# Where a tile's first two blocks of expert weights stand among TensorE's matmuls, in a product-key expert stage

## The chip, the cores and the metric

The program runs on one core of a Trainium2 chip. The time is device microseconds for one execution of the whole program. The kernel before takes 3343.85 us, the median of 3 runs (3343.53 to 3346.45). It has four layers one after the other; the change lies in the second half of the third one (L2, the product-key experts), which takes some 1200 us of the span, from about 1530 to 2757 us.

## The reference, cut to what matters

4096 tokens (32 x 128) of 256 features pass through the product-key layer. Per token it takes queries of the normalized input, finds the best 8 of 64 keys in each of two halves for 8 heads, combines them to the best 8 of 64 pairs, and adds up 64 experts of two 256-vectors each:

```python
q = (xn @ w_q.T).reshape(b, s, 2, NH, KD).transpose(2, 0, 1, 3, 4)
sim = jnp.einsum('pbnhd,hkpd->pbnhk', q, keys_p)
scores, idx = jax.lax.top_k(sim, K)
all_scores = (scores[0][..., :, None] + scores[1][..., None, :]).reshape(b, s, NH, K * K)
...
indices = jnp.take_along_axis(all_idx, pk, axis=-1)
wd = down[indices]
hmid = jnp.einsum('bnd,bnhkd->bnhk', inputs, wd)
hmid = jax.nn.sigmoid(sc) * jax.nn.gelu(hmid, approximate=False)
wu = up[indices]
return jnp.einsum('bnhk,bnhkd->bnd', hmid, wu)
```

## The kernel before, in words

The stage doesn't gather experts. The indices stay under 64 x 64 = 4096, so it multiplies every token with all 4096 experts and weights the products with a matrix that is zero where an expert was not picked. The 32 tiles of 128 tokens are worked in turn; two neighbouring tiles are a pair. Everything is float32 but the matrices that spread the weights (float16). In the names below, t is the tile, p the pair, b one of NB = 8 blocks of 16 tokens in a tile, and c one of 16 units of 256 experts.

TensorE's program for a tile is `tile(t)`. Before the change it holds, in this order:

- `similarity(t + 1)` (L2108): the next tile's scores against all keys, in two halves s0 and s1 of 512 columns, each in a PSUM bank of its own. It needs the normalized tile of the next turn.
- `hidden(p + 1, c)` (L2119): the product of the next pair's tokens with 256 experts, 4 matmuls. There are 16 units for a pair, 8 in each of its tiles. They use two PSUM banks in turn; ScalarE takes each one out with a Gelu (L2030). These are the expert products of the change's name. The last pair's two tiles (t = 30 and 31) have none, since there is no pair after it.
- the 8 blocks (L2149), 16 matmuls each: each multiplies two one-hot matrices, `lohot` and `hisig`, into a block's weights for all 4096 experts. A block needs three things: its PSUM bank (two banks, w0, w2, ... in the one and w1, w3, ... in the other, so block b waits until VectorE has read block b - 2), `hot_ready` (GpSimd) and `lohot_ready` (VectorE).
- the sum over the experts (L2165): 64 records of 256 columns, which start when the last two blocks have been weighed. Four matmul groups of the next tile (`picked`, L2128 and L2131) stand at step 28 of 32 of it; they turn the picked indices and their weights into columns.

A float32 matmul of the program is two records of the trace, so a half similarity is 4 records and a unit 8; a block's matmul is one record.

VectorE's program for a tile is `experts` and then `picks`. `spread(t, b)` makes two one-hot matrices, `hihot` (L2296), which GpSimd waits for, and `lohot` (L2297). `weigh(t, s, b)` (L2284) multiplies a block's weights from PSUM onto the Gelu's results. There are HOT_BUFS = 3 buffers, so `spread` runs two blocks ahead: spread 0, spread 1, read_sums (L2322), spread 2, weigh 0, spread 3, weigh 1, the maxima of half s0 (L2209), spread 4, weigh 2, spread 5, weigh 3, spread 6, weigh 4, the places in half s0 (L2215), spread 7, weigh 5, weigh 6, weigh 7, and then all of `picks(t + 1)`, which starts with half s1.

GpSimd does one thing in the stage: for each block two multiplications (L2022) from `hihot` to `hisig`, the first as soon as that `hihot` is there.

All three orders are written out by hand; engines meet only at semaphores, and each works through its own list in order.

Of the kernel before, what the change touches and what calls it, by code (L numbers as in the profile page):

```python
# [17 lines left out]
KC = D // P  # L18
# [1870 lines left out]
ECH = PK_EXPERTS // P  # L1889
PICKS = PK_HEADS * PK_TOP  # L1890
TB = 16
TP = TB // 2
HOT_BUFS = 3
# [5 lines left out]
UNITS = ECH // 2  # L1899


def product_key_experts(nc, keep, w, experts_w, x_dram):

    tag = "pk"
    with ExitStack() as ctx:
        def sb(name, shape, dt=F32):
            return ctx.enter_context(nc.sbuf_tensor(f"{tag}_{name}", shape, dt))

        def sem(name):
            return keep["semaphore"](f"{tag}_{name}")  # L1910
# [4 lines left out]
        wm = sb("wm", [P, KC, 2 * PK_HEADS * PK_KEYS])  # L1915
# [12 lines left out]
        xb = sb("xb", [P, 2, KC, P])  # L1928
# [18 lines left out]
        lohot = sb("lohot", [P, HOT_BUFS, TP, P], F16)  # L1947
        hihot = sb("hihot", [P, HOT_BUFS, TP, ECH], F16)
        hisig = sb("hisig", [P, HOT_BUFS, 2, TP, 2, ECH], F16)
# [4 lines left out]
        NB = P // TB  # L1954

        def bank(n):
            return ctx.enter_context(nc.psum_tensor(f"{tag}_ps{n}", [P, 512], F32))

        sims = Ring(f"{tag}_sims", sem, [bank(0), bank(1)], ["s0", "s1"])
# [3 lines left out]
        wts = Ring(f"{tag}_wts", sem, [bank(6), bank(7)], [f"w{b}" for b in range(NB)])  # L1963
# [9 lines left out]
        xb_ready = sem("xb_ready")  # L1973
# [3 lines left out]
        hot_ready = sem("hot_ready")  # L1977
        hihot_ready = sem("hihot_ready")
        sigs_ready = sem("sigs_ready")
        lohot_ready = sem("lohot_ready")  # L1980
# [5 lines left out]
        @block.sync  # L1986
        def _(sp):
            for g in range(GROUPS):
                at = slice(g * G * D, (g + 1) * G * D)
                sp.dma_start(x_dram[:, at], X[:, g * G:(g + 1) * G, :].rearrange("p a n -> p (a n)")).then_inc(  # L1990
                    x_stored[g], 16)
                if g == 1:
                    for dst, src in ((wq, w["wq"]), (keys, w["keys"]), (gamma[:, :], w["gamma"]),
                                     (beta[:, :], w["beta"])):
                        sp.dma_start(dst, src).then_inc(w_loaded, 16)
            for t in range(TILES):
                if t % G == 0:
                    sp.wait_ge(x_stored[t // G], 16)
                if t >= 2:
                    tail.wait_taken(sp, t - 2, "y")  # L2000
                sp.dma_start(xo[:, t % 2, :], x_dram[:, t * D:(t + 1) * D]).then_inc(xo_loaded[t % 2], 16)
# [75 lines left out]
        @block.tensor  # L2077
        def _(pe):
            for r in (sims, cols, tail, hid, wts, xt):
                r.start_empty(pe)  # L2080

            def columns(g):
                for n in range(2):
                    xt.claim(pe, g, f"xt{n}")
                    for u in (2 * n, 2 * n + 1):
                        pe.wait_ge(xn_ready, g * G + u + 1)
                        for k in range(KC):
                            at = k * D + (u % 2) * P
                            ins = pe.transpose(xt.bank(f"xt{n}")[:, at:at + P], xn[:, u, k * P:(k + 1) * P],
                                               ident[:, :])  # L2090
                    xt.filled(ins)

            def fold(k, half):
                if k == 0 and half == 0:
                    pe.wait_ge(w_loaded, 64)
                for c in range(half * PK_HEADS, (half + 1) * PK_HEADS):
                    at = (c % PK_HEADS) * PK_KEYS
                    ins = pe.matmul(ps_w[2 * k + half][:, at:at + PK_KEYS], wq[:, c, k * P:(k + 1) * P],
                                    keys[:, c, :], start=True, stop=True)
                if k == KC - 1 and half == 1:  # L2100
                    ins.then_inc(folded, 1)

            def similarity(t):
                pe.wait_ge(xb_ready, t + 1)
                for n in range(2):
                    sims.claim(pe, t, f"s{n}")
                    for k in range(KC):
                        ins = pe.matmul(sims.bank(f"s{n}")[:, :], xb[:, t % 2, k, :], wm[:, k, n * 512:(n + 1) * 512],  # L2108
                                        start=(k == 0), stop=(k == KC - 1))
                    sims.filled(ins)  # L2110

            def hidden(p, c):
                hid.claim(pe, p, f"h{c}")
                if p == 0:
                    xt.wait_taken(pe, 0, "xt0")
                for j in range(2):
                    for k in range(KC):
                        e = 2 * c + j
                        ins = pe.matmul(hid.bank(f"h{c}")[:, j * 2 * P:(j + 1) * 2 * P], downT[:, k, e * P:(e + 1) * P],  # L2119
                                        XT[:, p, k, :], start=(k == 0), stop=(k == KC - 1))  # L2120
                hid.filled(ins)

            def picked(t):
                pe.wait_ge(rows_ready, t + 1)
                for r in range(2):
                    side = cols.bank("cols")[r * PICKS:(r + 1) * PICKS, :]
                    for n in range(2):
                        pe.matmul(side[:, n * PICKS:(n + 1) * PICKS], rows[:, n, :], identh[:, r:P:2], start=True,  # L2128
                                  stop=True, skip_group_check=True)
                    for n in range(2):  # L2130
                        ins = pe.matmul(side[:, (1 + n) * P:(2 + n) * P], rows[:, 2 + n, :], sel[:, r, :],  # L2131
                                        start=True, stop=True, skip_group_check=True)
                cols.filled(ins)

            def tile(t):
                p, s = t // 2, t % 2
                more, ahead = t + 1 < TILES, p + 1 < PAIRS
                if more:
                    similarity(t + 1)
                if ahead:  # L2140
                    hidden(p + 1, s * UNITS // 2)
                for b in range(NB):
                    wts.claim(pe, t, f"w{b}")
                    pe.wait_ge(hot_ready, t * NB + b + 1)
                    pe.wait_ge(lohot_ready, t * NB + b + 1)
                    buf = b % HOT_BUFS
                    for j in range(TP):
                        for n in range(2):
                            ins = pe.matmul(wts.bank(f"w{b}")[:, j * 2 * ECH:(j + 1) * 2 * ECH],  # L2149
                                            lohot[:, buf, j, :],  # L2150
                                            hisig[:, buf, n, j, :, :].rearrange("p r c -> p (r c)"),
                                            start=(n == 0), stop=(n == 1))
                    wts.filled(ins)
                    if ahead and b % 2 == 1 and b < NB - 1:
                        for c in (b, b + 1):
                            hidden(p + 1, s * UNITS // 2 + c)
                if ahead:
                    hidden(p + 1, s * UNITS // 2 + NB - 1)
                tail.claim(pe, t, "y")
                for b in (NB - 2, NB - 1):  # L2160
                    wts.wait_taken(pe, t, f"w{b}")
                for c in range(ECH):
                    if more and c == PICKED_AT:
                        picked(t + 1)
                    ins = pe.matmul(tail.bank("y")[:, 0:D], act_h[:, p % 2, c, s * P:(s + 1) * P], up[:, c, :],  # L2165
                                    start=(c == 0), stop=(c == ECH - 1))
                tail.filled(ins)

            experts_w.wait(pe)
            for g in range(GROUPS):  # L2170
                columns(g)
                if 3 <= g < 7:
                    fold((g - 3) // 2, (g - 3) % 2)
                if g >= 1:
                    hidden(0, g - 1)
            for c in range(GROUPS - 1, GROUPS + 1):
                hidden(0, c)
            pe.wait_ge(consts, 5)
            similarity(0)
            for c in range(GROUPS + 1, UNITS):  # L2180
                hidden(0, c)
            picked(0)
            for t in range(TILES):
                tile(t)
# [594 lines left out]
```

## Time and profile before

| What | Value |
|---|---|
| Median of 3 runs | 3343.85 us |
| Span of the profiled execution | 3341.5 us, so 2.35 us below the median |
| TensorE busy over the span | 3086.9 us (92%) |
| VectorE busy over the span | 2345.8 us (70%) |
| GpSimd busy over the span | 940.4 us (28%) |
| One regular tile of the stage | 36.54 us; TensorE busy 35.79, VectorE 32.31, GpSimd 16.29 |

The profile comes from one execution. A timeline merges consecutive records of one kind into a row, with the start of the first, the time to the end of the last, and their count. Records of TensorE overlap, since matmuls are pipelined: a float32 record of 256 columns is shown 0.38 us long and the next one starts 0.22 us after it. What a piece costs is therefore the distance between the starts of two rows, not its own length. An idle time in brackets stands before the row, with what ended it. The table's third row says that TensorE is nearly always at work in the stage, and its idle time says little on what else might be shortened; where it stands still inside a tile is to be read from the timeline.

### The profile page before, as it was taken

Reading aid. Unit: us, or ns where it says so; the run is one execution under the profiler, and the core shown is the slowest. Engines: PE = TensorE matmul, PEld = TensorE weight load, DVE = VectorE, ACT = ScalarE, POOL = GpSimd, SP = SyncE. Lnnn points to the kernel's source line nnn. Section 1 sums busy time; section 2 is a strip of 40 time slices with the busy share of each in tenths; the row PEclk is TensorE's granted clock in tenths of the full one; section 3 lists DMA queues with packets and bytes.
Section 4 is the critical chain, followed back from the end, with each engine's and each line's share of the span. In section 5 each row is a group of like instructions: output and inputs, shape, how many; then the busy total and the mean of one; then the engine's idle time right before and its main releaser. Section 6 shows DMA issues by size and latency. Waiting matters only on the chain. (4 is left out here: it accounts for less than half of the span.)

```text
span 3341.5 us, 63191 instructions
## 1 busy us (share of the span) xinstructions
PE 3086.9 (92%) x25558; PEld 2279.4 (68%) x25558; DVE 2345.8 (70%) x6201; ACT 1098.5 (33%) x1925; POOL 940.4 (28%) x1001
## 2 busy tenths in 40 slices
PE   5999999899499988897999999999999977998999
PEld 4777666566377755576788888888888865776544
DVE  5778355111277879765888888888888875777665
ACT  3454311122145669654222222222222203444000
POOL 2342000133134310000444444344444432432000
PEclk9999999899799999998999999999999978999999
DMA  3100220143400000302000000000000002000000
GB/s 130 40 27 2 73 73 20 52 112 96 136 27 27 14 12 1 127 26 86 4 4 4 4 6 5 4 6 4 4 4 6 4 3 91 27 27 2 13 19 19
DMA packets 82688, 112.16 MB, mean 34 GB/s; under 512 B 12256, under 2 KB 62688, under 8 KB 82016
## 3 DMA queue, kind: packets, MB, share of 16 engines
q1 hardware_dynamic: 76256, 99.60, 9.0%
q0 software_dynamic: 6144, 8.52, 1.3%
q8 instruction: 205, 3.36, 0.4%
q14 instruction: 83, 0.68, 0.1%
HBM read 87.00 MB, written 21.10 MB: 32 GB/s over the span
## 5 line engine op out<-in xcount | busy, mean ns | idle before, releaser
L2022 POOL TENSOR_TENSOR pk_hisig<-pk_hihot,pk_sigs 128x512 f16<-128x512 f16 x512 | 520.8, 1045 | 693.0 <-DVE pk_hihot L2296 692.2
L2119 PE MATMUL pk_ps<-X,ew_downT 128*128 128x256 f32 x2048 | 480.6, 385 | 0.0
L2165 PE MATMUL pk_ps<-ew_up,pk_act_h 128*128 128x256 f32 x2048 | 461.2, 384 | 1.7 <-DVE pk_act_h L2284 1.7
L2165 PEld LDWEIGHTS pk_ps<-ew_up,pk_act_h 128*128 128x128 f32 x2048 | 390.2, 192 | 57.7 <-issue 2.0
L2119 PEld LDWEIGHTS pk_ps<-X,ew_downT 128*128 128x128 f32 x2048 | 381.1, 191 | 60.1 <-issue 14.8
L2030 ACT ACTIVATE pk_act_h<-pk_ps 128x512 f32<-128x512 f32 x256 | 152.9, 598 | 573.5 <-PE pk_ps L2119 573.5
L2297 DVE TENSOR_TENSOR pk_lohot<-pk_iota_h,pk_ps 128x1024 f16<-128x1024 f16 x256 | 310.0, 1211 | 0.0
L580 DVE RECIPROCAL a_rden<-a_ps_o 128x256 f32<-128x256 f32 x96 | 168.3, 1753 | 158.9 <-PE a_ps_o L465 158.8
L569 DVE TENSOR_REDUCE a_mx<-a_ps_s 128x8 f32<-128x1024 f32 x192 | 226.0, 1219 | 54.1 <-PE a_ps_s L439 54.0
L273 ACT ACTIVATE a_pT<-a_ps_t 128x512 f32<-128x512 f32 x384 | 208.8, 598 | 142.1 <-PE a_ps_t L448 142.0
L2284 DVE TENSOR_TENSOR pk_act_h<-pk_act_h,pk_ps 128x512 f32<-128x512 f32 x256 | 171.4, 679 | 89.3 <-PE pk_ps L2149 89.3
L2490 PE MATMUL mo_ps<-mw_we,mo_xnT 128*128 128x512 f32 x512 | 225.6, 599 | 0.0
L574 DVE TENSOR_TENSOR a_probs<-a_ps_s,a_mx 128x1024 f32<-128x1024 f32 x192 | 225.1, 1214 | 0.0
L448 PE MATMUL a_ps_t<-ident,a_probs 128*128 128x128 f32 x1536 | 209.4, 279 | 4.1 <-ACT a_pT L273 4.1
L365 POOL TENSOR_TENSOR X<-a_y,a_tmp 128x256 f32<-128x256 f32 x96 | 69.8, 728 | 484.3 <-ACT a_y L280 482.9
L448 PEld LDWEIGHTS a_ps_t<-ident,a_probs 128*128 128x128 f32 x1536 | 171.3, 142 | 47.2 <-issue 29.2
L2149 PE MATMUL pk_ps<-pk_hisig,pk_lohot 128*128 128x64 f16 x4096 | 149.9, 195 | 40.9 <-DVE pk_act_h L2284 24.3
L2149 PEld LDWEIGHTS pk_ps<-pk_hisig,pk_lohot 128*128 128x128 f16 x4096 | 142.3, 99 | 63.4 <-DVE pk_act_h L2284 37.5
L2490 PEld LDWEIGHTS mo_ps<-mw_we,mo_xnT 128*128 128x128 f32 x512 | 97.2, 192 | 116.9 <-issue 116.9
L1319 DVE TENSOR_TENSOR ro_tmp<-ro_ps,ro_b 128x256 f32<-128x256 f32 x32 | 13.6, 425 | 212.7 <-PE ro_ps L1290 212.7
L462 PE MATMUL a_ps_o<-a_pT,a_v 128*32 128x128 f32 x3072 | 158.6, 278 | 2.7 <-DVE a_oT L584 2.7
L465 PE MATMUL a_ps_o<-a_pT,a_ones 128*32 128x128 f32 x3072 | 154.3, 273 | 0.0
(352 smaller groups left out, 5229.6 us busy)
## 6 DMA issues: line engine op xcount, KB each, us to landing
ro_w<-in_L_W SPq DMA_DIRECT2D x16, 1024.0 KB, 7.3
a_ctx_t<-in_ctxT SPq DMA_DIRECT2D x24, 512.0 KB, 3.8
a_tau<-in_tau SPq DMA_DIRECT2D x24, 256.0 KB, 4.1
a_delta<-in_delta SPq DMA_DIRECT2D x24, 256.0 KB, 4.4
X<-in_x SPq DMA_DIRECT2D x4, 1024.0 KB, 9.6
row_dram<-sh_row SPq DMA_DIRECT2D x8, 512.0 KB, 3.2
sum_dram<-sh_new SPq DMA_DIRECT2D x8, 512.0 KB, 2.9
X<-sum_dram SPq DMA_DIRECT2D x4, 1024.0 KB, 9.4
```

Of the source, the lines that this page charges most:

```text
L273: act.activation(pT[:, 4 * j:4 * j + 4, :], ps_t[j % 2][:, :].rearrange("p (h n) -> p h n", h=4), ACT.Exp).then_inc(t_taken, 1)
L448: ins = pe.transpose(ps_t[j % 2][:, c * P:(c + 1) * P], probs[:, parity, j, c, :], ident[:, :])
L569: dve.tensor_reduce(maxima[n], halves[n], AX_X, ALU.max).then_inc(max_ready, 1)
L574: dve.tensor_tensor(probs[:, parity, 2 * n:2 * n + 2, :, :].rearrange("p c r n -> p r c n"), halves[n], mx[:, 8 * n:8 * n + 8].rearrange(" ...
L580: dve.reciprocal(rden[:, :], ps_o[:, D:2 * D]).then_inc(den_ready, 1)
L2022: ins = pool.tensor_tensor(hisig[:, buf, n, :, :, :], hi, sig2.broadcast_to([P, TP, 2, ECH]), ALU.mult)
L2119: ins = pe.matmul(hid.bank(f"h{c}")[:, j * 2 * P:(j + 1) * 2 * P], downT[:, k, e * P:(e + 1) * P], XT[:, p, k, :], start=(k == 0), stop=(k ...
L2149: ins = pe.matmul(wts.bank(f"w{b}")[:, j * 2 * ECH:(j + 1) * 2 * ECH], lohot[:, buf, j, :], hisig[:, buf, n, j, :, :].rearrange("p r c -> ...
L2165: ins = pe.matmul(tail.bank("y")[:, 0:D], act_h[:, p % 2, c, s * P:(s + 1) * P], up[:, c, :], start=(c == 0), stop=(c == ECH - 1))
L2284: wts.take(dve.tensor_tensor(hv, hv, wts.bank(f"w{b}")[:, :].rearrange("p (j c) -> p c j", c=ECH), ALU.mult), f"w{b}")
L2297: ins = dve.tensor_tensor(lohot[:, buf, :, :], *against(0, P))
L2490: ins = pe.matmul(main.bank(f"e{q}_{u}")[:, :], xnT[:, s, k, u * P:(u + 1) * P], we[:, k, 2 * q:2 * q + 2, :].rearrange("p e n -> p (e n)" ...
```

## The change

In `tile(t)` the next similarities are cut in two halves and blocks 0 and 1 are put between and behind them. The first three units of expert products follow in a row, and blocks 2 to 7 with the other units come as before. Nothing is added or left out: the same matmuls, waits and semaphore counts are there, in another order on TensorE. The lists of VectorE, ScalarE, GpSimd and the DMA queues are the same. A block's code is moved into a function of its own.

```diff
-            def similarity(t):
-                pe.wait_ge(xb_ready, t + 1)
-                for n in range(2):
-                    sims.claim(pe, t, f"s{n}")
...
+            def similarity(t, n):
+                if n == 0:
+                    pe.wait_ge(xb_ready, t + 1)
+                sims.claim(pe, t, f"s{n}")
...
+            def block_weights(t, b):
+                wts.claim(pe, t, f"w{b}")
+                pe.wait_ge(hot_ready, t * NB + b + 1)
+                pe.wait_ge(lohot_ready, t * NB + b + 1)
+                buf = b % HOT_BUFS
+                for j in range(TP):
+                    for n in range(2):
+                        ins = pe.matmul(wts.bank(f"w{b}")[:, j * 2 * ECH:(j + 1) * 2 * ECH],
...
             def tile(t):
                 p, s = t // 2, t % 2
                 more, ahead = t + 1 < TILES, p + 1 < PAIRS
-                if more:
-                    similarity(t + 1)
+                for b in range(2):
+                    if more:
+                        similarity(t + 1, b)
+                    block_weights(t, b)
                 if ahead:
                     hidden(p + 1, s * UNITS // 2)
-                for b in range(NB):
-                    wts.claim(pe, t, f"w{b}")
...
+                    for c in (1, 2):
+                        hidden(p + 1, s * UNITS // 2 + c)
+                for b in range(2, NB):
+                    block_weights(t, b)
                     if ahead and b % 2 == 1 and b < NB - 1:
                         for c in (b, b + 1):
                             hidden(p + 1, s * UNITS // 2 + c)
```

TensorE in one regular tile of the program before. Line 2108 is the similarities, 2119 the expert products, 2149 the blocks (16 matmuls each), 2165 the sum:

```order
L2108 MATMUL pk_ps<-pk_wm,pk_xb 128x512 x4
L2119 MATMUL pk_ps<-X,ew_downT 128x256 x4
L2149 MATMUL pk_ps<-pk_hisig,pk_lohot 128x64 x32
L2119 MATMUL pk_ps<-X,ew_downT 128x256 x8
L2149 MATMUL pk_ps<-pk_hisig,pk_lohot 128x64 x32
L2119 MATMUL pk_ps<-X,ew_downT 128x256 x8
```

The same place in the changed program, whose lines have moved: 2108 is still the similarities, 2119 is now the blocks, 2132 the expert products:

```order
L2108 MATMUL pk_ps<-pk_wm,pk_xb 128x512 x2
L2119 MATMUL pk_ps<-pk_hisig,pk_lohot 128x64 x16
L2108 MATMUL pk_ps<-pk_wm,pk_xb 128x512 x2
L2119 MATMUL pk_ps<-pk_hisig,pk_lohot 128x64 x16
L2132 MATMUL pk_ps<-X,ew_downT 128x256 x12
L2119 MATMUL pk_ps<-pk_hisig,pk_lohot 128x64 x32
L2132 MATMUL pk_ps<-X,ew_downT 128x256 x8
```

Blocks 0 and 1 moved ahead of the first unit, and block 0 ahead of the second half of the similarities; the work ahead of block 2 is the same in all.

TensorE in tile 30, the only one with similarities but without expert products, before:

```order
L2165 MATMUL pk_ps<-ew_up,pk_act_h 128x256 x4
L2108 MATMUL pk_ps<-pk_wm,pk_xb 128x512 x4
L2149 MATMUL pk_ps<-pk_hisig,pk_lohot 128x64 x128
L2165 MATMUL pk_ps<-ew_up,pk_act_h 128x256 x28
L2128 MATMUL pk_ps<-pk_identh,pk_rows 64x64 x2
```

And in the changed program, where 2172 is the sum:

```order
L2172 MATMUL pk_ps<-ew_up,pk_act_h 128x256 x4
L2108 MATMUL pk_ps<-pk_wm,pk_xb 128x512 x2
L2119 MATMUL pk_ps<-pk_hisig,pk_lohot 128x64 x16
L2108 MATMUL pk_ps<-pk_wm,pk_xb 128x512 x2
L2119 MATMUL pk_ps<-pk_hisig,pk_lohot 128x64 x112
L2172 MATMUL pk_ps<-ew_up,pk_act_h 128x256 x28
```

Here, too, block 0 moved ahead of the second half, and the other seven blocks stand in a row behind it.

## Rows read from the trace of the kernel before

**Rows 1.** the page: busy time of each engine, and the granted clock in 40 slices.
```profile
span 3341.5 us, 63191 instructions
...
PE 3086.9 (92%) x25558; PEld 2279.4 (68%) x25558; DVE 2345.8 (70%) x6201; ACT 1098.5 (33%) x1925; POOL 940.4 (28%) x1001
...
PEclk9999999899799999998999999999999978999999
```

**Rows 2.** windows: two regular tiles, then the tile without expert products; (x) counts instructions.
```profile
core 0: us, PE busy (x) PEld busy (x) DVE busy (x) ACT busy (x) POOL busy (x), PEclk, DMA share, GB/s
...
2320.97:2357.51 36.54, 35.79 (x274) 29.74 (x273) 32.31 (x117) 8.75 (x14) 16.29 (x17) 1.00 0.02 5
...
2686.30:2720.00 33.70, 23.43 (x187) 18.46 (x187) 31.05 (x115) 0.26 (x1) 15.47 (x16) 0.75 0.01 5
```

**Rows 3.** waits of the whole stage: us in total, times, longest us.
```profile
DVE pk_act_h L2284 <- PE pk_ps L2149: 89.3, 63, 2.6
...
PE pk_ps L2149 <- DVE pk_act_h L2284: 24.3, 32, 1.0
```

**Rows 4.** TensorE in order of time, one tile: start us, us, what, [idle before].
```profile
2320.97 3.60 PE L2108 MATMUL pk_ps<-pk_wm,pk_xb 128*128 128x512 f32 x8
2324.41 1.89 PE L2119 MATMUL pk_ps<-X,ew_downT 128*128 128x256 f32 x8
2326.13 1.10 PE L2149 MATMUL pk_ps<-pk_hisig,pk_lohot 128*128 128x64 f16 x32
2327.06 3.70 PE L2119 MATMUL pk_ps<-X,ew_downT 128*128 128x256 f32 x16
2330.60 1.10 PE L2149 MATMUL pk_ps<-pk_hisig,pk_lohot 128*128 128x64 f16 x32
...
2335.07 1.10 PE L2149 MATMUL pk_ps<-pk_hisig,pk_lohot 128*128 128x64 f16 x32
...
2339.54 0.63 PE L2149 MATMUL pk_ps<-pk_hisig,pk_lohot 128*128 128x64 f16 x16
2340.92 0.63 PE L2149 MATMUL pk_ps<-pk_hisig,pk_lohot 128*128 128x64 f16 x16 [0.75 <-DVE pk_act_h L2284]
2341.38 1.97 PE L2119 MATMUL pk_ps<-X,ew_downT 128*128 128x256 f32 x8
2343.19 12.25 PE L2165 MATMUL pk_ps<-ew_up,pk_act_h 128*128 128x256 f32 x56
```

**Rows 5.** VectorE in order of time, the same tile.
```profile
2319.68 0.42 DVE L2296 TENSOR_TENSOR pk_hihot<-pk_iota_h,pk_ps 128x256 f16<-128x256 f16 x1 [0.74 <-ACT pk_sigs L2071]
...
2323.28 1.21 DVE L2297 TENSOR_TENSOR pk_lohot<-pk_iota_h,pk_ps 128x1024 f16<-128x1024 f16 x1
2326.80 0.69 DVE L2284 TENSOR_TENSOR pk_act_h<-pk_act_h,pk_ps 128x512 f32<-128x512 f32 x1 [2.31 <-PE pk_ps L2149]
...
2328.86 0.68 DVE L2284 TENSOR_TENSOR pk_act_h<-pk_act_h,pk_ps 128x512 f32<-128x512 f32 x1
...
2331.97 0.68 DVE L2284 TENSOR_TENSOR pk_act_h<-pk_act_h,pk_ps 128x512 f32<-128x512 f32 x1
...
2336.10 0.68 DVE L2284 TENSOR_TENSOR pk_act_h<-pk_act_h,pk_ps 128x512 f32<-128x512 f32 x1
...
2338.30 0.40 DVE L2296 TENSOR_TENSOR pk_hihot<-pk_iota_h,pk_ps 128x256 f16<-128x256 f16 x1
```

**Rows 6.** GpSimd in order of time, the same tile.
```profile
2320.18 6.05 POOL L2022 TENSOR_TENSOR pk_hisig<-pk_hihot,pk_sigs 128x512 f16<-128x512 f16 x6 [15.90 <-DVE pk_hihot L2296]
...
2338.77 2.04 POOL L2022 TENSOR_TENSOR pk_hisig<-pk_hihot,pk_sigs 128x512 f16<-128x512 f16 x2 [1.60 <-DVE pk_hihot L2296]
```

**Rows 7.** TensorE, VectorE's wait in the tile without expert products.
```profile
2704.55 1.01 PE L2149 MATMUL pk_ps<-pk_hisig,pk_lohot 128*128 128x64 f16 x16 [2.64 <-POOL pk_hisig L2022]
...
2688.64 1.21 DVE L2297 TENSOR_TENSOR pk_lohot<-pk_iota_h,pk_ps 128x1024 f16<-128x1024 f16 x1
2690.43 0.69 DVE L2284 TENSOR_TENSOR pk_act_h<-pk_act_h,pk_ps 128x512 f32<-128x512 f32 x1 [0.58 <-PE pk_ps L2149]
```

More of the change, by code:

```diff
@@ L2101, in fold @@
                     ins.then_inc(folded, 1)
-            def similarity(t):
-                pe.wait_ge(xb_ready, t + 1)
-                for n in range(2):
-                    sims.claim(pe, t, f"s{n}")
[L2107 to L2110, printed above, removed]
+            def similarity(t, n):
+                if n == 0:
+                    pe.wait_ge(xb_ready, t + 1)
+                sims.claim(pe, t, f"s{n}")
+                for k in range(KC):
+                    ins = pe.matmul(sims.bank(f"s{n}")[:, :], xb[:, t % 2, k, :], wm[:, k, n * 512:(n + 1) * 512],
+                                    start=(k == 0), stop=(k == KC - 1))
+                sims.filled(ins)
+            def block_weights(t, b):
[6 more added lines that the diff above has]
+                        ins = pe.matmul(wts.bank(f"w{b}")[:, j * 2 * ECH:(j + 1) * 2 * ECH],
+                                        lohot[:, buf, j, :],
+                                        hisig[:, buf, n, j, :, :].rearrange("p r c -> p (r c)"),
+                                        start=(n == 0), stop=(n == 1))
+                wts.filled(ins)
             def hidden(p, c):
@@ L2137, in tile @@
                 more, ahead = t + 1 < TILES, p + 1 < PAIRS
-                if more:
-                    similarity(t + 1)
+                for b in range(2):
+                    if more:
+                        similarity(t + 1, b)
+                    block_weights(t, b)
                 if ahead:
                     hidden(p + 1, s * UNITS // 2)
-                for b in range(NB):
-                    wts.claim(pe, t, f"w{b}")
[L2144 to L2153, printed above, removed]
+                    for c in (1, 2):
+                        hidden(p + 1, s * UNITS // 2 + c)
+                for b in range(2, NB):
+                    block_weights(t, b)
                     if ahead and b % 2 == 1 and b < NB - 1:
@@ L2178, in _ @@
             pe.wait_ge(consts, 5)
-            similarity(0)
+            for n in range(2):
+                similarity(0, n)
             for c in range(GROUPS + 1, UNITS):
```

## The prediction

> **What bounds the kernel now.** I read the page first. It shows TensorE busy for 92% of the span and its clock granted in full nearly everywhere [rows 1], so a change on TensorE is worth what it takes off TensorE's own list or off its stalls. The window of one regular tile shows 35.79 us of TensorE's work in 36.54 us, at a granted clock of 1.00 (2.4 GHz), and 32.31 us of VectorE's [rows 2]. The waits of the stage then show that both wait for each other: VectorE's weigh (L2284) waits 89.3 us for blocks, TensorE's blocks 24.3 us in 32 waits for VectorE [rows 3]. The timeline of one tile says where. TensorE stands still once, ahead of block 7, for 0.75 us [rows 4]; VectorE stands still for 2.31 us ahead of weigh 0 [rows 5].
>
> What ends TensorE's stall is read from three timelines together. Block 7 starts at 2340.92 [rows 4]. The trace names weigh (L2284), but GpSimd's last pair of multiplications for block 7 runs from 2338.77 for 2.04 us, to 2340.81, 0.11 us ahead of the block [rows 6]. That pair starts 0.47 us after VectorE's spread 7 (2338.30), and spread 7 comes 2.20 us after weigh 4 starts (2336.10) [rows 5]. So the chain is: weigh 4, the places in half s0, spread 7, GpSimd, block 7, in all 2340.92 - 2336.10 = 4.82 us. Without the stall block 7 would come one block (half of 2327.06 - 2326.13 = 0.93, so 0.465 us) after block 6 at 2339.54. It comes 1.38 after it, so the real loss is 0.915 us a tile [rows 4].
>
> I count all places from the tile's first similarity at 2320.97. Before: block 0 at 5.16, block 2 at 9.63, block 4 at 14.10, weigh 0 at 5.83, weigh 2 at 11.00, weigh 4 at 15.13, block 7 at 19.95 [rows 4, 5].
>
> **TensorE's pieces, in the new order.** All similarities take 2324.41 - 2320.97 = 3.44 us, a half 1.72. A unit after float32 work takes 2326.13 - 2324.41 = 1.72. Two units after blocks take 2330.60 - 2327.06 = 3.54, about 0.09 more than two such units; the row of 8 records after block 7 says the same, 1.97 long against 1.89 for the unit after the similarities. So going from a block back to float32 weights costs 0.08 to 0.09 us [rows 4]. I take 0.085.
>
> The change adds one such return: block 0 to s1. The one from block 1 to units replaces the old one. Going from float32 to a block costs nothing in the old tile, as the unit at 1.72 shows. The trace has no block straight after a 512-column record. I take nothing for it; from below, the new return could also be free behind the longer records, and from above each of the two switches to a block could show what a similarity record has beyond its spacing (0.59 long, 3.44 / 8 = 0.43 apart): 0.16.
>
> New places: block 0 at 1.72, s1 at 2.27, block 1 at 3.99, three units from 4.54, block 2 at 9.72, block 4 at 14.19. Thus TensorE's own work before block 2 is 0.085 us longer than before.
>
> **Are blocks 0 and 1 ready so early?** GpSimd's six first multiplications start at 2320.18 and take 6.05 us [rows 6], so block 0's are done after a third, at 2322.20, and block 1's at 2324.21. With the 0.11 us to TensorE that is 1.34 and 3.35 in the tile, against 1.72 and 3.99. Cover: 0.38 and 0.64 us. VectorE's `lohot` for them is done earlier still, since spread 0 starts at 2319.68 and even spread 2's `lohot` ends at 2324.49 [rows 5]. Their banks were given back before the last sum began. No stall; if the cover were gone, everything queued behind block 0 (s1, block 1, three units) would slide by the lack.
>
> **VectorE in the new order.** Weigh 0 follows spread 2's `lohot` without a wait, at 3.44 (VectorE's next row starts about 0.08 before the end shown). That is 2.39 us earlier than now, and the 2.31 us wait goes. Weigh 1 comes 2.06 later, at 5.50 (block 1 is long there). Weigh 2 could come 3.11 later, at 8.61. But block 2 is no earlier than before: it starts at 9.72, and weigh 0 shows how long after a block's start its weigh can begin (2326.80 - 2326.13 = 0.67). So weigh 2 starts at 10.39. A wait of 1.8 us stands here in place of the old one, and of the 2.39 us gained 0.61 are left. Weigh 4 could follow 4.13 later [rows 5], at 14.52. Block 4, though, starts at 14.19 and lets weigh 4 start at 14.86: a second small wait, of 0.34 us. Against the old 15.13, 0.27 us are left. With the chain of 4.82 us block 7 starts at 19.68 instead of 19.95, and the stall that was 0.915 us is still about 0.56.
>
> From block 7 on nothing changes its distance: the last unit, the sum, the next tile's picks (which start after weigh 7 and so move with block 7), the next tile's first spread. ScalarE gets three units 1.73 apart instead of one and two, with 0.60 us for a Gelu; it keeps up. So the new period is 36.54 - 0.27 = 36.27 us.
>
> **The sum.** 30 tiles with expert products, 0.27 us each: 8.2 us. In tile 30 weigh 0 waits 0.58 us, and spread 2's `lohot` would have let it start at 2689.77 instead of 2690.43 [rows 7]; block 7 there waited 2.64 us for GpSimd, which is fed by VectorE, so the whole chain moves by 0.66 us. Tile 31 keeps its order. Together 8.9 us. The profiled execution's span of 3341.5 becomes 3332.6; it stood 2.35 us below the median of the runs, so the time is 3343.85 - 8.9 = 3334.9 us. The clock falls to 0.75 of full speed on the mean in tile 30 [rows 2], and where it falls can shift with everything else; I allow 2 us either way for that. The last sum's first 56 records take 12.25 us at the full clock [rows 4], so such a shift is small against the stage.
>
> A weight load hidden behind the running matmul is what the Trainium skill describes ("TensorE: Matmul & The Clock Gate", section "Step-by-step: what each phase is for": the next weights are loaded while the current matmul runs). By that rule the added return from block 0 to s1 would cost nothing; the gain would be 0.355 us in each of 30 tiles, 11.3 us with tile 30. The row that is 1.97 long instead of 1.89 shows otherwise [rows 4], and I go by it. The same page, section "A second HAM failure mode: psum-queue depth-cycling", says that short pauses between matmul groups can make the clock drop again and again. That would speak against cutting the similarities; the window with the present stall shows 1.00 granted [rows 2], and the change makes that stall shorter, so I give it nothing of its own.
>
> **The rivals.**
>
> - *The pieces interleave at a price, and most of the gain is eaten.* TensorE's work before block 2 grows by d per tile, and the gain is 0.36 - d as long as block 4 lets weigh 4 go. With one further 0.09 us at each of the two switches from a half similarity to a block, d is 0.265 and the gain 0.09 us x 30 + 0.7 = 3.5 us: 3340.4 us, no change by measurement. For it: a block right behind such records isn't in the trace. Against it: units switch to blocks for nothing.
> - *Slower: block 0 blocks s1.* TensorE can't pass block 0 while its weights or GpSimd's half are late. If each half similarity had to end wholly before its block, and each block before what follows, the overhang of the one (0.59 - 0.43 = 0.16) and of the other (0.63 long, 0.465 apart: 0.17) would be lost twice. Then d is 0.66 and the tile 0.30 us longer: 3343.85 + 30 x 0.30 - 0.66 = 3352.2 us. It decides from d over 0.36 on, or from block 0's half of GpSimd 0.27 + 0.38 us later than now. Against it: 0.38 us of cover, and GpSimd's pair starts right after spread 0.
> - *The stall goes altogether.* If weigh 4 were bound by VectorE alone, or block 7's wait by something that moves with weigh 0, TensorE's 0.915 us go, less 0.085: 0.83 x 30 = 25 us, 3318.9. Against it: block 4's place in the list is the same, and weigh 4 reads it.
> - *The change does nothing:* weigh 0 and 1 come early, and weigh 2 starts where it did. By the places above block 2 would allow it 0.61 us earlier, so this needs VectorE itself to be 1.78 us later than its durations say. It goes with the first rival.
>
> **How the numbers follow.** What this kernel's runs can tell from no change is about 0.2%, 6.7 us, that is, a time under 3337.2 is faster. My forecast, 3334.9 (from 3331 with the return free to 3337 with d at 0.15), has a chance of 0.70. The first rival and "does nothing" have 0.19, the slower one 0.07, the stall gone 0.04. Faster is thus 0.74, same 0.19, slower 0.07. The range goes down by the free return and 2 us of clock, to 3330.5, and up through most of the first rival, to 3341.5.
>
> **What the profile after would show.** Block 0 starts 1.7 us after the first similarity, block 1 at 4.0, block 2 at 9.7, without an idle time ahead of blocks 0 and 1. VectorE's wait ahead of weigh 0 is gone, one of about 1.8 us stands ahead of weigh 2 and one of 0.3 ahead of weigh 4. Block 7 comes 19.7 us after the first similarity, TensorE's idle time there falls from 0.75 to about 0.4, and a tile takes 36.27 us. I am wrong if block 2 comes later than 9.9 (the first two rivals), if weigh 4 starts ahead of 14.7, or if a new wait appears at the sum or at `picked`.

## The result, and the profile after

The changed kernel takes 3334.11 us, the median of 6 runs (3329.89 to 3336.57), against 3344.15 us for the kernel before (6 runs beside them). The ratio is 0.9966, with a 95% interval of 0.9956 to 0.9976: 10 us or 0.34% faster. The forecast was 3334.9.

The page of the profile after: the span, the engines' busy time and the granted clock in 40 slices.

```profile
span 3332.7 us, 63191 instructions
...
PE 3087.9 (93%) x25558; PEld 2281.4 (68%) x25558; DVE 2351.6 (71%) x6201; ACT 1097.8 (33%) x1925; POOL 938.3 (28%) x1001
...
PEclk9999999899799999998999999999999988999999
```

TensorE's and VectorE's busy times are what they were within 6 us [rows 1]; the span is 8.8 us shorter. Next the windows of one regular tile and of tile 30, which has no expert products.

```profile
core 0: us, PE busy (x) PEld busy (x) DVE busy (x) ACT busy (x) POOL busy (x), PEclk, DMA share, GB/s
2643.66:2679.93 36.27, 35.87 (x273) 29.78 (x272) 32.51 (x117) 7.46 (x13) 16.23 (x17) 1.00 0.02 5
2679.93:2713.60 33.67, 24.16 (x197) 19.03 (x197) 30.95 (x115) 0.26 (x1) 15.43 (x16) 0.80 0.02 5
```

A regular tile takes 36.27 us instead of 36.54 [rows 2], as forecast. The waits of the whole stage (us in total, times, longest):

```profile
DVE pk_act_h L2292 <- PE pk_ps L2119: 71.1, 92, 2.0
...
PE pk_ps L2119 <- issue: 19.9, 37, 1.4
```

VectorE's wait for blocks fell from 89.3 to 71.1 us, but there are 92 waits instead of 63 [rows 3]: one large wait became smaller ones elsewhere. TensorE's waits for blocks, 24.3 us in 32 under VectorE's name before [rows 3], now stand with 19.9 us in 37 under "issue", which means that the profile shows no releaser for them. The timeline of TensorE in one tile shows the new order (L2108 similarities, L2119 blocks, L2132 expert products).

```profile
2643.66 1.88 PE L2108 MATMUL pk_ps<-pk_wm,pk_xb 128*128 128x512 f32 x4
2645.38 0.63 PE L2119 MATMUL pk_ps<-pk_hisig,pk_lohot 128*128 128x64 f16 x16
2645.84 1.96 PE L2108 MATMUL pk_ps<-pk_wm,pk_xb 128*128 128x512 f32 x4
2647.64 0.63 PE L2119 MATMUL pk_ps<-pk_hisig,pk_lohot 128*128 128x64 f16 x16
2648.11 5.43 PE L2132 MATMUL pk_ps<-X,ew_downT 128*128 128x256 f32 x24
2653.37 1.10 PE L2119 MATMUL pk_ps<-pk_hisig,pk_lohot 128*128 128x64 f16 x32
...
2657.84 1.10 PE L2119 MATMUL pk_ps<-pk_hisig,pk_lohot 128*128 128x64 f16 x32
...
2662.31 0.63 PE L2119 MATMUL pk_ps<-pk_hisig,pk_lohot 128*128 128x64 f16 x16
2663.34 0.63 PE L2119 MATMUL pk_ps<-pk_hisig,pk_lohot 128*128 128x64 f16 x16 [0.40 <-issue]
```

Counted from 2643.66, block 0 starts at 1.72 us, block 1 at 3.98, block 2 at 9.71, block 4 at 14.18 and block 7 at 19.68. The forecast had 1.72, 3.99, 9.72, 14.19 and 19.68. No idle time stands ahead of blocks 0 and 1; the one ahead of block 7 went from 0.75 us [rows 4] to 0.40. The return from block 0 to half s1 costs what the return to units did: 2647.64 - 2645.84 = 1.80 us for a half that took 1.72 ahead of it. The weight loads of that return, a row of TensorE's loads, show where the 0.08 us sit:

```profile
2645.81 0.30 PEld L2108 LDWEIGHTS pk_ps<-pk_wm,pk_xb 128*128 128x128 f32 x2
```

The first of the two loads starts together with the block's last matmul, 0.03 us ahead of its own matmul, and the second, shown 0.19 us long, starts 0.11 us after the first. In the records that follow, each load starts together with the matmul ahead of it, 0.43 us before its own, and no time is lost. The first load has only 0.03 us of the block's last matmul ahead of it, and the other 0.08 us show. That is a reading of the rows; no run changed the length of the matmul ahead of a load.

VectorE in the same tile (L2305 is `lohot`, L2292 weigh, L2304 `hihot`):

```profile
2645.96 1.22 DVE L2305 TENSOR_TENSOR pk_lohot<-pk_iota_h,pk_ps 128x1024 f16<-128x1024 f16 x1
2647.09 0.68 DVE L2292 TENSOR_TENSOR pk_act_h<-pk_act_h,pk_ps 128x512 f32<-128x512 f32 x1
...
2649.15 0.68 DVE L2292 TENSOR_TENSOR pk_act_h<-pk_act_h,pk_ps 128x512 f32<-128x512 f32 x1
...
2654.04 0.69 DVE L2292 TENSOR_TENSOR pk_act_h<-pk_act_h,pk_ps 128x512 f32<-128x512 f32 x1 [1.69 <-PE pk_ps L2119]
...
2658.51 0.69 DVE L2292 TENSOR_TENSOR pk_act_h<-pk_act_h,pk_ps 128x512 f32<-128x512 f32 x1 [0.26 <-PE pk_ps L2119]
...
2660.71 0.40 DVE L2304 TENSOR_TENSOR pk_hihot<-pk_iota_h,pk_ps 128x256 f16<-128x256 f16 x1
...
2662.16 1.50 DVE L2292 TENSOR_TENSOR pk_act_h<-pk_act_h,pk_ps 128x512 f32<-128x512 f32 x2
```

Weigh 0 follows `lohot` without a wait, 3.43 us into the tile instead of 5.83 [rows 5]. Then 1.69 us of waiting stand ahead of weigh 2, where there was none, and 0.26 us ahead of weigh 4, which starts at 14.85 instead of 15.13. That is the forecast's 14.86. GpSimd in the same tile:

```profile
2642.87 8.05 POOL L2022 TENSOR_TENSOR pk_hisig<-pk_hihot,pk_sigs 128x512 f16<-128x512 f16 x8 [15.90 <-DVE pk_hihot L2304]
...
2661.20 2.04 POOL L2022 TENSOR_TENSOR pk_hisig<-pk_hihot,pk_sigs 128x512 f16<-128x512 f16 x2 [1.96 <-DVE pk_hihot L2304]
```

Its last pair ends at 2663.24, 0.10 us ahead of block 7, as before [rows 6].

**Where the 10 us are.** From the record of the first similarity of the stage to the end of the last sum, the profile before has 1188.94 us and the one after 1178.90: 10.04 us less. The 30 tiles with expert products give 7.98 of it, 0.265 each but for tile 0, which gives 0.29 (from the first record of tile 0 to the first of tile 30, 1097.87 and 1089.89 us). Tile 30 gives 0.67, as block 7 comes 17.55 us after the tile's first record instead of 18.22. The other 1.4 us weren't in my sum, only in its margin. They lie in the last two sums over the experts. First after, then before:

```profile
2697.48 1.01 PE L2119 MATMUL pk_ps<-pk_hisig,pk_lohot 128*128 128x64 f16 x16 [2.64 <-POOL pk_hisig L2022]
2699.36 14.22 PE L2172 MATMUL pk_ps<-ew_up,pk_act_h 128*128 128x256 f32 x56 [0.87 <-DVE pk_act_h L2292]
```

```profile
2706.43 15.14 PE L2165 MATMUL pk_ps<-ew_up,pk_act_h 128*128 128x256 f32 x56 [0.87 <-DVE pk_act_h L2284]
```

The same 56 records take 14.22 us instead of 15.14, and the 64 of the last tile 16.24 instead of 16.70. A tile with the full clock all through takes 12.25 us for the 56 [rows 4]. The windows give the granted clock as the third value from the end; the first is the low stretch of tile 30, the second its sum. After:

```profile
2689.56:2703.21 13.65, 7.90 (x73) 6.69 (x74) 12.53 (x54) 0.00 (x0) 6.18 (x7) 0.50 0.01 1
2699.36:2713.50 14.14, 14.14 (x56) 11.94 (x56) 12.46 (x66) 0.26 (x1) 0.00 (x0) 0.86 0.00 1
```

Before:

```profile
2695.07:2712.14 17.07, 9.76 (x78) 8.05 (x79) 15.91 (x73) 0.26 (x1) 7.74 (x8) 0.50 0.01 1
2706.43:2721.50 15.07, 15.07 (x56) 12.47 (x56) 12.45 (x66) 0.26 (x1) 0.00 (x0) 0.81 0.00 1
```

The clock falls to half (0.50, 1.2 GHz) while TensorE stands between the blocks of tile 30, for 0.7 to 2.6 us each time. It is still at half when the sum starts, for another 5.71 us before the change and 3.85 us after it, so the sum's mean is 0.86 against 0.81. In the last tile the low stretch is 17.07 us long in both, and it reaches 5.4 us into the sum before and 4.4 after. The rest of the program, where nothing was changed, gave 1.3 us back in this pair of profiles (2152.5 and 2153.8 us).

### The profile page after: what moved, and what is told of

Its sections match the earlier page's. It is cut to its first block and busy times, and to the rows that moved or that the text cites. A ratio compares the mean times of both kernels' runs of the same rounds, so it can differ in the third digit from the quotient of the medians.

```text
span 3332.7 us, 63191 instructions
## 1 busy us (share of the span) xinstructions
PE 3087.9 (93%) x25558; PEld 2281.4 (68%) x25558; DVE 2351.6 (71%) x6201; ACT 1097.8 (33%) x1925; POOL 938.3 (28%) x1001
## 5 line engine op out<-in xcount | busy, mean ns | idle before, releaser
L2132 PE MATMUL pk_ps<-X,ew_downT 128*128 128x256 f32 x2048 | 475.6, 386 | 0.0
L2132 PEld LDWEIGHTS pk_ps<-X,ew_downT 128*128 128x128 f32 x2048 | 381.8, 191 | 46.6 <-issue 0.5
L2305 DVE TENSOR_TENSOR pk_lohot<-pk_iota_h,pk_ps 128x1024 f16<-128x1024 f16 x256 | 310.9, 1214 | 0.0
L2292 DVE TENSOR_TENSOR pk_act_h<-pk_act_h,pk_ps 128x512 f32<-128x512 f32 x256 | 175.1, 684 | 75.1 <-PE pk_ps L2119 71.1
L2119 PEld LDWEIGHTS pk_ps<-pk_hisig,pk_lohot 128*128 128x128 f16 x4096 | 146.9, 99 | 83.3 <-issue 46.3
L2119 PE MATMUL pk_ps<-pk_hisig,pk_lohot 128*128 128x64 f16 x4096 | 155.5, 195 | 29.6 <-issue 19.9
```

Of the source, the lines that this page charges most:

```text
L2292: wts.take(dve.tensor_tensor(hv, hv, wts.bank(f"w{b}")[:, :].rearrange("p (j c) -> p c j", c=ECH), ALU.mult), f"w{b}")
L2305: ins = dve.tensor_tensor(lohot[:, buf, :, :], *against(0, P))
```

## The experiments

A difference of a few us can't be read from the medians alone. Outside this stage the profiles of the twelve kernels differ by up to 5.6 us (2149.6 to 2155.2 us), though no kernel changes anything there. So beside each median stands the length of a regular tile in the trace, which repeats within 0.01 us; the first tile is about 1.8 us longer in all kernels, and in some tile 28 is 0.1 to 0.2 us longer. The reference points are 36.54 us a tile for the kernel before and 36.27 for the changed one. Each "before" is the median of the runs on the same chip. In the diffs, S0 and S1 are the halves of the similarities, B0 to B7 the blocks and H0 to H7 a tile's units of expert products. The changed kernel is S0 B0 S1 B1 H0 H1 H2 B2 B3 H3 H4 B4 B5 H5 H6 B6 B7 H7. The line with a minus is the kernel that an experiment starts from: the changed one in 1, 3 and 7, the kernel before in 2, and experiment 3's in 4.

**1. Without the split.**

```diff
-S0 B0 S1 B1 H0 H1 H2 B2 B3 H3 H4 B4 B5 H5 H6 B6 B7 H7
+S0 S1 B0 B1 H0 H1 H2 B2 B3 H3 H4 B4 B5 H5 H6 B6 B7 H7
```

> Both halves of the similarities first, then blocks 0 and 1, three units, and the rest as in the changed kernel. My theory (block 4's place sets weigh 4, and a return from a block to float32 weights costs 0.085 us): one return less, so blocks 2 and 4 start 9.63 and 14.10 us into the tile, weigh 4 at 14.77, block 7 at 19.59, a tile takes 36.18 us, 0.36 under the kernel before and 0.09 under the changed one; 3344.15 - 30 x 0.36 = 3333.4 us. Weigh 0 starts at 4.11, 0.67 later than in the changed kernel, and that costs nothing. Rival (the start of weigh 0 is what counts, so block 0 must stand inside the similarities): the tile gets slower than the changed one, up to 36.27 + 0.67, no better than before.

Measured: 3334.79 us, before 3344.73, ratio 0.9970 (0.9959 to 0.9981). TensorE in one tile:

```profile
2240.49 3.60 PE L2108 MATMUL pk_ps<-pk_wm,pk_xb 128*128 128x512 f32 x8
...
2250.12 1.10 PE L2119 MATMUL pk_ps<-pk_hisig,pk_lohot 128*128 128x64 f16 x32
...
2260.09 0.63 PE L2119 MATMUL pk_ps<-pk_hisig,pk_lohot 128*128 128x64 f16 x16 [0.40 <-issue]
...
2276.68 1.88 PE L2108 MATMUL pk_ps<-pk_wm,pk_xb 128*128 128x512 f32 x4
```

The tile takes 36.19 us, block 2 starts at 9.63 and block 7 at 19.60. The split is not what gains; it costs its return, 0.08 us a tile. The median shows none of it, since the split kernels win about 2 us from tile 30 on (last section), and the runs scatter.

**2. Only the units moved.**

```diff
-S0 S1 H0 B0 B1 H1 H2 B2 B3 H3 H4 B4 B5 H5 H6 B6 B7 H7
+S0 S1 H0 B0 B1 H1 B2 B3 H2 H3 B4 B5 H4 H5 H6 B6 B7 H7
```

> The kernel before with similarities, first unit and blocks 0 and 1 in their old places, but only one unit between blocks 1 and 2, two between 3 and 4, and three between 5 and 6. My theory: weigh 0 still waits for block 0 at 5.83 us and VectorE's own chain from there puts weigh 4 at 15.13 and block 7 at 19.95; a tile stays at 36.5 us, 3344 us. Blocks 3 and 5 stall a little for their banks instead. Rival (block 4's place alone sets the end of the chain): block 4 comes 1.7 us earlier, the stall ahead of block 7 is gone, a tile takes 35.6 us, 3317 us.

Measured: 3359.08 us, before 3344.73, ratio 1.0044 (1.0030 to 1.0058): slower, and a miss of mine. A tile takes 37.02 us.

```profile
2225.60 0.63 PE L2119 MATMUL pk_ps<-pk_hisig,pk_lohot 128*128 128x64 f16 x16
2226.77 0.63 PE L2119 MATMUL pk_ps<-pk_hisig,pk_lohot 128*128 128x64 f16 x16 [0.54 <-DVE pk_act_h L2300]
...
2230.77 0.63 PE L2119 MATMUL pk_ps<-pk_hisig,pk_lohot 128*128 128x64 f16 x16
2231.94 0.63 PE L2119 MATMUL pk_ps<-pk_hisig,pk_lohot 128*128 128x64 f16 x16 [0.54 <-DVE pk_act_h L2300]
...
2237.66 1.10 PE L2119 MATMUL pk_ps<-pk_hisig,pk_lohot 128*128 128x64 f16 x32
...
2254.72 0.59 PE L2108 MATMUL pk_ps<-pk_wm,pk_xb 128*128 128x512 f32 x1
```

GpSimd's pair for block 3:

```profile
2224.63 2.04 POOL L2022 TENSOR_TENSOR pk_hisig<-pk_hihot,pk_sigs 128x512 f16<-128x512 f16 x2 [1.67 <-DVE pk_hihot L2312]
```

The stall ahead of block 7 is indeed gone, but TensorE stands still ahead of blocks 3 and 5 instead, 1.17 us after the block in front of each, where 0.465 are needed: 0.70 us twice against 0.915 once. The rival's gain did not come, but neither did my 36.5 us. VectorE did what I said: weigh 0 starts at 5.83 us and weigh 4 at 15.12. What I had wrong was TensorE's side, where I called the stalls little and reckoned with the bank alone; with them block 7 comes at 20.43 instead of 19.95. GpSimd's pair for block 3 ends at 2226.67, 0.10 us ahead of the block. The trace again names weigh, but weigh 1 starts at 2225.59, 1.18 us ahead of the block, and experiment 5 will show that a bank is back 0.72 us after its weigh starts. From `hihot` 3 (2224.13) to block 3 it takes 2.64 us (0.50 to GpSimd, 2.04 there, 0.10 to TensorE), and VectorE makes `hihot` 3 only after weigh 0. Block 5 is the same, 0.10 us behind its pair. So this run does not show what block 4's place would give if no block ahead of it stalled; experiment 3 shows that.

**3. Blocks 0 and 1 early, and the units moved.**

```diff
-S0 B0 S1 B1 H0 H1 H2 B2 B3 H3 H4 B4 B5 H5 H6 B6 B7 H7
+S0 S1 B0 B1 H0 H1 B2 B3 H2 H3 B4 B5 H4 H5 H6 B6 B7 H7
```

> Blocks 0 and 1 right after the unsplit similarities, then two units, blocks 2 and 3, two units, blocks 4 and 5, three units, blocks 6 and 7, one unit. My theory: weigh 0 at 4.11 us, and block 2 (7.91) and block 4 (12.38) come before VectorE wants them, so weigh 4 starts at 13.4 and block 7 could start at 18.2, but TensorE gets there only at 19.04: no stall is left. A tile takes TensorE's work alone, 35.62 us; 30 x 0.915 = 27.5 us less, 3316.7 us. Rival (the stall ahead of block 7 has another source than the chain from weigh 4): the stall stays near 0.4 us and the time near 3333. A third way: the next tile's picks become late, since weigh 7 starts 0.13 us later against the sum; their slack at picked is some 0.35 us.

Measured: 3318.78 us, before 3344.73, ratio 0.9919 (0.9906 to 0.9933).

```profile
2231.92 3.60 PE L2108 MATMUL pk_ps<-pk_wm,pk_xb 128*128 128x512 f32 x8
...
2250.49 1.10 PE L2119 MATMUL pk_ps<-pk_hisig,pk_lohot 128*128 128x64 f16 x32
...
2267.54 1.88 PE L2108 MATMUL pk_ps<-pk_wm,pk_xb 128*128 128x512 f32 x4
```

35.62 us in the tile shown and 35.63 on the mean of the regular ones; blocks 6 and 7 stand in one row without a stall. With the two kernels before it this is the table of four: blocks 0 and 1 early alone, 36.19; units moved alone, 37.02; both, 35.63; neither, 36.54. The two moves don't add: the units gain 0.56 us when the blocks are early and lose 0.48 when they are not.

**4. The same with the split.**

```diff
-S0 S1 B0 B1 H0 H1 B2 B3 H2 H3 B4 B5 H4 H5 H6 B6 B7 H7
+S0 B0 S1 B1 H0 H1 B2 B3 H2 H3 B4 B5 H4 H5 H6 B6 B7 H7
```

> As the one before, but with block 0 between the halves of the similarities. TensorE is then the only bound, so this measures the added return by itself. My theory: 0.085 us a tile more than the unsplit one, 35.70 us, less 0.66 us once in tile 30: 3344.15 - 30 x 0.83 - 0.66 = 3318.6 us, 2 us behind the unsplit one. Rival (weights are always loaded behind the running matmul, a return after 512 columns is free): the same 35.62 us as unsplit. Rival (each half similarity must end before its block): 0.4 us or more a tile behind it, 3328 us.

Measured: 3316.07 us, before 3344.73, ratio 0.9911 (0.9896 to 0.9926). A tile takes 35.71 us, 0.08 more than unsplit: the return, measured where TensorE alone is the bound. It is neither the free return nor the 0.4 us of the slower rival. The medians stand the other way round than I expected, by 2.7 us with overlapping intervals; the stage itself takes 1161.99 us against 1161.65, since from tile 30 on 2.1 of the 2.5 us of 30 returns come back.

**5. Spread 7 ahead of the places.** TensorE's list as before the change; VectorE's:

```diff
                     if b + HOT_BUFS - 1 < NB and b != 5:
                         spread(t, b + HOT_BUFS - 1)
                     weigh(t, s, b)
+                    if b == 4:
+                        spread(t, 7)
```

> The kernel before with TensorE's list untouched; VectorE makes spread 7 right after weigh 4 and the places in half s0 after it, so weigh 5 keeps its time and GpSimd gets block 7's hihot 1.6 us earlier. It separates the two things that end the stall ahead of block 7 in the same moment. My theory (GpSimd's half ends the stall; the bank is free about 0.83 us after weigh 5 starts): block 7 starts at 19.6 instead of 19.95, a tile takes 36.2 us, 30 x 0.34 = 10 us less, 3334 us, and a stall of some 0.6 us stays, now for the bank. Rival (the trace's name for the wait is right, the bank of weigh 5 is given back 1.17 us after it starts): nothing moves, 36.54 us a tile, 3344.5 us.

Measured: 3331.91 us, before 3346.10, ratio 0.9956 (0.9942 to 0.9969); 36.12 us a tile. TensorE's blocks 6 and 7 and the next tile; VectorE's weigh 5 to 7; GpSimd:

```profile
2333.47 0.63 PE L2149 MATMUL pk_ps<-pk_hisig,pk_lohot 128*128 128x64 f16 x16
2334.42 0.64 PE L2149 MATMUL pk_ps<-pk_hisig,pk_lohot 128*128 128x64 f16 x16 [0.32 <-DVE pk_act_h L2284]
...
2351.02 1.45 PE L2108 MATMUL pk_ps<-pk_wm,pk_xb 128*128 128x512 f32 x3
```

```profile
2333.70 2.09 DVE L2284 TENSOR_TENSOR pk_act_h<-pk_act_h,pk_ps 128x512 f32<-128x512 f32 x3
```

```profile
2324.94 8.22 POOL L2022 TENSOR_TENSOR pk_hisig<-pk_hihot,pk_sigs 128x512 f16<-128x512 f16 x8 [1.06 <-DVE pk_hihot L2296]
```

GpSimd is done at 2333.16, 1.26 us ahead of block 7, and block 7 now starts 0.72 us after weigh 5 does, where I had expected 0.83; that makes the tile 36.12 instead of 36.2. In the changed kernel block 7 starts 1.18 after weigh 5 (2662.16, above), and in the kernel before 1.17 after it (weigh 5 at 2339.75), so by those 0.72 us the bank had been back for some 0.45. There it was GpSimd that ended the stall, and the trace's name for the wait [rows 4] (weigh, L2284) was wrong; here the same name is right.

**6. Places after weigh 5.** TensorE's list as before the change; VectorE's:

```diff
-                    if more and b == 4:
+                    if more and b == 5:
                         places_of_half(t + 1, 0)
```

> The kernel before with TensorE's list untouched; VectorE does the places in half s0 after weigh 5 instead of after weigh 4, so both spread 7 and weigh 5 come 1.6 us earlier. My theory (the chain from weigh 4 over the places is what holds block 7): no stall, a tile takes TensorE's work of 35.62 us, or up to 35.75 if the picks, 0.3 us later against the sum, come late for picked; 3317 to 3321 us. Rival (blocks 0 and 1 have to be early for a gain): the stall stays, 3344 us.

Measured: 3313.31 us, before 3346.10, ratio 0.9905 (0.9890 to 0.9920).

```profile
2335.35 3.60 PE L2108 MATMUL pk_ps<-pk_wm,pk_xb 128*128 128x512 f32 x8
...
2353.92 1.10 PE L2149 MATMUL pk_ps<-pk_hisig,pk_lohot 128*128 128x64 f16 x32
...
2370.98 1.45 PE L2108 MATMUL pk_ps<-pk_wm,pk_xb 128*128 128x512 f32 x3
```

35.63 us a tile with the old order on TensorE: the chain over the places held block 7, and the early blocks were never needed. One number changed in VectorE's list gives 0.91 us a tile against the change's 0.27. In the stage, with the low clock of the last tiles, that is 27.7 us against 10.0, and by the medians 32.8 against 10.0.

**7. Block 1 behind the first unit.**

```diff
-S0 B0 S1 B1 H0 H1 H2 B2 B3 H3 H4 B4 B5 H5 H6 B6 B7 H7
+S0 B0 S1 H0 B1 H1 H2 B2 B3 H3 H4 B4 B5 H5 H6 B6 B7 H7
```

> The changed kernel, but the first unit stands ahead of block 1: half s0, block 0, half s1, unit, block 1, two units, block 2 and so on; the same count of returns. My theory: weigh 0 at 3.44 us as in the changed kernel, weigh 1 waits for block 1 and starts at 6.4 instead of 5.5, and that costs nothing, since weigh 2 waits for block 2 until 10.39 either way; 36.27 us a tile, 3334.5 us. Rival (each block that comes earlier gives its share): some 0.1 to 0.2 us of the 0.27 are lost, 3338 to 3341 us.

Measured: 3334.62 us, before 3346.10, ratio 0.9967 (0.9955 to 0.9979). 36.27 us a tile, to the hundredth as in the changed kernel. What VectorE gains ahead of block 2 beyond what block 2 lets through is worth nothing.

**8. Split in tile 30 alone**, on top of experiment 3:

```diff
+                if not ahead:
+                    block_weights(t, 0)
                 if more:
                     similarity(t + 1, 1)
-                block_weights(t, 0)
+                if ahead:
+                    block_weights(t, 0)
```

> The order with two, two, three and one units and unsplit similarities, but in tile 30, which has no expert products, block 0 stands between the halves. My theory: 35.62 us a tile, and the tile 30 gets 0.66 us shorter, as it did in the changed kernel: 0.7 us less than the order without it, some 3317 us, which no run can tell; the trace shows it. Rival: no change in tile 30.

Measured: 3317.31 us, before 3346.10, ratio 0.9917 (0.9903 to 0.9930). From tile 30's first record to the end of the stage it takes 68.50 us, against 71.15 in experiment 3: 2.65 less, not 0.66, and a miss of mine. Block 7 of the tile comes 0.67 us earlier, as expected, and the rest is the clock: the sums of the last two tiles take 13.75 and 16.00 us against 15.06 and 16.66.

**9. The changed kernel with the places after weigh 5**, the edit of experiment 6 on top of the change:

> The changed kernel with VectorE's places in half s0 after weigh 5, so both ways out of the stall in one kernel. My theory: the stall is gone by the move of the places alone, and the changed order on TensorE then only adds its return after block 0: 35.71 us a tile against 35.63 with the kernel before's order, 30 x 0.085 = 2.6 us more, less 0.7 in tile 30: 3315 us, no gain over the places alone. Rival (the two gains add): 0.27 us a tile less, 35.36 us, 3305 us.

Measured: 3318.36 us, before 3345.92, ratio 0.9921 (0.9907 to 0.9935). 35.71 us a tile. Block 0 and blocks 6 and 7 in one tile:

```profile
2342.55 0.63 PE L2119 MATMUL pk_ps<-pk_hisig,pk_lohot 128*128 128x64 f16 x16
...
2359.49 1.10 PE L2119 MATMUL pk_ps<-pk_hisig,pk_lohot 128*128 128x64 f16 x32
```

The gains don't add. With the stall gone, the changed order is 0.08 us a tile behind the old one.

**10. Places after weigh 5, split in tile 30 alone**, which there has S0 B0 S1 B1 and then B2 to B7:

> The kernel before's order on TensorE in all tiles with expert products, places after weigh 5, and in tile 30 alone the order half s0, block 0, half s1, block 1. My theory: 35.63 us a tile and 0.66 us less in tile 30 than with the places moved alone, 3312.6 us; it would be the fastest version, by less than a run can tell. Rival: nothing in tile 30, since the moved places hold back weigh 6 there.

Measured: 3314.80 us, before 3345.92, ratio 0.9908 (0.9893 to 0.9923). 35.63 us a tile; the stage takes 1158.69 us, 2.5 less than in experiment 6 (1161.22) and, with experiment 8's 1159.00, the least of all. By the median it can't be told from experiment 6. Both beat the kernel before and the changed one clearly.

## Why the prediction was right

- *The bound.* It was TensorE's list with one stall ahead of block 7, and that is shown: with the stall gone a tile takes 35.63 us, the forecast's 36.54 - 0.915 (experiments 3 and 6). The 92% that I read are the whole span's; in a regular tile TensorE is busy for 35.79 of 36.54 us, 98% [rows 2].
- *The chain that ends the stall.* It runs from weigh 4 over the places, spread 7 and GpSimd to block 7, in 4.82 us. It is shown by taking the places out (experiment 6), and GpSimd as its last part by moving spread 7 alone (experiment 5). In the changed kernel it takes 2663.34 - 2658.51 = 4.83.
- *The return at 0.085 us.* It measured 0.08 in experiments 1 and 4 and in the changed tile. A return wholly hidden, by which I would have had 11.3 us, did not happen, ahead of neither 256-column nor 512-column records; my row held.
- *Blocks 0 and 1 ready in time.* No idle time stands ahead of them in a regular tile. There is none in tile 0 either, where the clock was low at the start (0.57 on the mean of half s0).
- *Block 2 and block 4 as the new limits.* The waits are 1.69 and 0.26 us against the forecast's 1.8 and 0.34. The difference is one of counting: I took distances between starts, and the idle time shown starts at the end of the row before, which is 0.08 later. Weigh 4 starts 0.01 off. Experiment 7 shows that more head start ahead of block 2 is worthless.
- *The rest of the tile.* The granted clock of the regular tile stayed at 1.00. No wait stands ahead of the sum or at `picked` in a regular tile, and ScalarE waits 1.13 us for each of the units 1 and 2, so it keeps up.
- *The sum.* I wrote 8.2 us for 30 tiles, though 30 x 0.27 is 8.1; measured are 7.98. Tile 30 gave 0.67 against 0.66. The 1.4 us of the clock came on top, inside the 2 us I had left for it either way; they go with the split (last section). That the median is within 0.8 us of the forecast is partly luck: the clock's 1.4 us were in no term, the rest of the program took 1.3 us back in the profile, and it moves by more than that between executions.
- *The rivals.* Switching at a price and the blocked half would have pushed block 2 back by 0.265 and 0.66 us a tile; it starts 0.08 later than before, at 9.71, so neither happened. "Does nothing" didn't either: VectorE stands ready 1.69 us ahead of weigh 2. I had its condition wrong. To start weigh 2 where it did before, VectorE would have to be 2.39 us later (11.00 - 8.61); 1.78 us is where its lateness would begin to cost. The stall did not go altogether; for that blocks 2 and 4 have to come earlier too (experiment 3) or the places leave the chain (experiment 6).
- *The lower end.* With the return free my own sum gives 3343.85 - 11.3 = 3332.5 us, not the 3331 that stands beside it; the range's 3330.5 has the 2 us of clock in it and holds.
- What I lacked was a price for how early a block can be. In experiment 2 I priced the bank only, and the two stalls ahead of blocks 3 and 5 made it slower.

## What to carry to other kernels

When one engine stalls once in each turn, follow what releases it back through the other engines to the last place where that chain itself waited for the first engine: the gain of feeding it earlier ends there, 0.27 of 2.39 us here. Look then at what stands in the chain without being needed by it; taking the index search out of it gave 0.91 us a tile instead, without touching TensorE. Where an engine and its helper end a wait in the same moment, move one of them alone before believing the name in the trace.

## What the runs showed of the hardware

- The handover from GpSimd to TensorE took 0.10 to 0.11 us from the end shown to the block's start; block 7 in experiment 5 started 0.04 us after the end of weigh 5 (0.68 long).
- The return from the float16 blocks to float32 work: in the returns of the stage's regular tiles, before and after, the second float32 record starts 0.083 us later than the spacing of such records (0.299 us after the first instead of 0.216 with 256 columns, 0.51 instead of 0.43 with 512). From the start of the first weight load to that of the second it is 0.11 us, and only 0.03 of them lie behind the block's last matmul. The other way, from float32 to a block, the block's first matmul starts at the usual spacing, 0.216 or 0.43 us after the last float32 record.
- The clock in tile 30: over the six kernels with both halves first the 56 records of its sum take 14.70 to 15.38 us, over the six with block 0 between the halves 13.75 to 14.65. The clock is at 0.50 when these sums begin. The low stretch lasts 17.07 us in each of the first six, beginning 7.7 to 8.9 us after the tile's first record, and 13.65 us in each of the other six, beginning 8.4 to 9.8 us after it. So it comes back earlier in the split ones, 22.1 to 23.4 us into the tile against 24.7 to 25.9. With the earlier block 7 this gives the split kernels 68.08 to 69.33 us from tile 30's first record to the end of the stage, against 70.37 to 71.36. Neither pair of groups overlaps, six against six with one execution each, so I don't take it for scatter. Experiments 8 and 10 split tile 30 alone, and they have the short stretch too, so it is what happens in that tile that counts. Why the clock returns earlier there, no run shows.
